# A vision tower on one core: fewer weight bytes, a moved router exponent, more filler matmuls, and an earlier transpose

### What is the reference?

```python
# L0 tokens: 8 overlapping windows of 64x25 pixels per image, step 12
h = gelu(einsum('bnk,kd->bnd', unfold(x), L0_tok_weight) + bias)
...                      # sigmoid attention, routed gelu layer, 8-head attention
# L1_ffn: top 2 of 8 experts, all experts computed and weighted
probs = softmax(xt @ Wr + br); weights = top2(probs) / sum
h1 = gelu(einsum('end,edh->enh', layernorm(xt) * ln_g + ln_b, W1) + b1)
out = (weights * (h1 @ W2 + b2)).sum(experts)
...                      # L2_attn (4 heads, relative positions), L2_ffn (tree of 255 nodes)
# L3_ffn: rotary attention (4 heads), then top 2 of 8 experts
hh = silu(flat @ w1[e].T) * (flat @ w3[e].T)
out = out + weights[:, e:e + 1] * (hh @ w2[e].T)
```

### Which lines change?

The token weight is loaded once, into the lower 64 partitions, and ScalarE and VectorE each copy it into both halves. In the first expert layer ScalarE computes the four Gelus of the first pair of experts ahead of the router's exponent, with a table change on either side. The filler counts change at seven places: 14 to 22 ahead of the token matmuls, 14 to 18 and 0 to 2 around the transposes ahead of the first expert layer, 4 to 2 after its first up projection, and 10 to 17 in each of the two attentions that share `attention4`. In the Silu layer `features3(i + 1)`, the transpose of the gated features, is issued ahead of `up3(i, 1)` and `down3(i - 1)` instead of behind them.

```diff
             def table_for(func):
-                act.activation(table_probe[:, :], table_probe[:, :], func)
+                tables[0] += 1
+                act.activation(table_probe[:, tables[0]:tables[0] + 1], table_probe[:, 0:1], func)
...
-            for group in range(2):
-                act.dma_start(tok_nat[group * PATCH_H:(group + 1) * PATCH_H, :, :], tw).then_inc(sem("tok_w_in"), 16)
+            act.dma_start(tok_nat[0:PATCH_H, :, :], tw).then_inc(sem("tok_w_in"), 16)
...
-            act.wait_ge(sem("tok_w_in"), 32)
-            act.activation(tok_w[:, 0:PATCH_STEP, 0:D], tok_nat[:, 0:PATCH_STEP, :], ACT.Copy)\
-               .then_inc(sem("tok_w_split"), 1)
+            act.wait_ge(sem("tok_w_in"), 16)
+            for group in range(2):
+                act.activation(tok_w[group * PATCH_H:(group + 1) * PATCH_H, 0:PATCH_STEP, 0:D],
+                               tok_nat[0:PATCH_H, 0:PATCH_STEP, :], ACT.Copy).then_inc(sem("tok_w_split"), 1)
...
-            evac(small[:, 0, 0:Q * NE].rearrange("p (q e) -> p q e", q=Q),
-                 small[:, 1, 0:Q * NE].rearrange("p (q e) -> p q e", q=Q), "r1_shifted", 1, "r1_exp", ACT.Exp)
             table_for(ACT.Gelu)
...
             act.wait_ge(sem("f1_bias_ready"), 1)
-            for i in range(NE // 2):
+            gelu1(0)
+            table_for(ACT.Exp)
+            evac(small[:, 0, 0:Q * NE].rearrange("p (q e) -> p q e", q=Q),
+                 small[:, 1, 0:Q * NE].rearrange("p (q e) -> p q e", q=Q), "r1_shifted", 1, "r1_exp", ACT.Exp)
+            table_for(ACT.Gelu)
+            for i in range(1, NE // 2):
                 gelu1(i)
...
-            dve.wait_ge(sem("tok_w_in"), 32)
-            dve.tensor_copy(tok_w[:, 0:PATCH_STEP, D:2 * D], tok_nat[:, PATCH_STEP:2 * PATCH_STEP, :])\
+            dve.wait_ge(sem("tok_w_in"), 16)
+            for group in range(2):
+                dve.tensor_copy(tok_w[group * PATCH_H:(group + 1) * PATCH_H, 0:PATCH_STEP, D:2 * D],
+                                tok_nat[0:PATCH_H, PATCH_STEP:2 * PATCH_STEP, :]).then_inc(sem("tok_w_split"), 1)
+            dve.tensor_copy(tok_nat[PATCH_H:P, PATCH_W - 1, :], tok_nat[0:PATCH_H, PATCH_W - 1, :])\
                .then_inc(sem("tok_w_split"), 1)
...
-            stay_busy(0, 14)
-            pe.wait_ge(sem("tok_w_split"), 2)
+            stay_busy(0, 22)
+            pe.wait_ge(sem("tok_w_split"), 5)
...
-            stay_busy(3, 14)
+            stay_busy(3, 18)
             to_features(xs[3], 2, "x4_ready", "x4_tr")
+            stay_busy(3, 2)
...
             up1(0)
-            stay_busy(0, 4)
+            stay_busy(0, 2)
...
                 pe.wait_ge(sem(values), 1)
-                stay_busy(5, 10)
+                stay_busy(5, 17)
...
             for i in range(1, NE // 2):
+                if i < NE // 2 - 1:
+                    features3(i + 1)
                 up3(i, 1)
                 down3(i - 1)
-                if i < NE // 2 - 1:
-                    features3(i + 1)
```

More of the change, by code:

```diff
@@ L239, in vit_tower @@
         fn = sb("fn", [P, Q, D + 1])
-        table_probe = sb("table_probe", [1, 1])
+        table_probe = sb("table_probe", [1, 32])
         block = ctx.enter_context(nc.Block())
@@ L461, in centre @@
                        .then_inc(sem("centred"), 1)
+            tables = [0]
             def table_for(func):
-                act.activation(table_probe[:, :], table_probe[:, :], func)
+                tables[0] += 1
+                act.activation(table_probe[:, tables[0]:tables[0] + 1], table_probe[:, 0:1], func)
             tw = a["L0_tok_weight"].rearrange("(r c) d -> r c d", c=PATCH_W)
-            for group in range(2):
-                act.dma_start(tok_nat[group * PATCH_H:(group + 1) * PATCH_H, :, :], tw).then_inc(sem("tok_w_in"), 16)
+            act.dma_start(tok_nat[0:PATCH_H, :, :], tw).then_inc(sem("tok_w_in"), 16)
             act.wait_ge(*nth("probe_zeroed"))
             table_for(ACT.Gelu)
-            act.wait_ge(sem("tok_w_in"), 32)
-            act.activation(tok_w[:, 0:PATCH_STEP, 0:D], tok_nat[:, 0:PATCH_STEP, :], ACT.Copy)\
-               .then_inc(sem("tok_w_split"), 1)
+            act.wait_ge(sem("tok_w_in"), 16)
+            for group in range(2):
+                act.activation(tok_w[group * PATCH_H:(group + 1) * PATCH_H, 0:PATCH_STEP, 0:D],
+                               tok_nat[0:PATCH_H, 0:PATCH_STEP, :], ACT.Copy).then_inc(sem("tok_w_split"), 1)
             by_image = lambda ap: ap.rearrange("p (g j) -> p g j", g=GRP)
```

### Where does the old version spend its time?

How to read it: one execution, slowest core, us unless ns; L and a number is a source line. 1 busy time by engine, 2 the same in 40 slices (tenths; PEclk the granted TensorE clock), 3 DMA queues, 4 the chain that set the end, 5 groups by cost and what they waited for, 6 DMA issues and landing times.

```text
span 318.7 us, 4080 instructions
## 1 busy us (share of the span) xinstructions
PE 290.6 (91%) x1530; PEld 171.3 (54%) x1530; DVE 135.2 (42%) x399; ACT 103.0 (32%) x216; POOL 34.8 (11%) x58
## 2 busy tenths in 40 slices
PE   5498998998998999997997999999999999799976
PEld 2463555675764679485554554545465547553322
DVE  3224436577126324374375111223071658445423
ACT  1335552324525453335453111111033010307410
POOL 7001701000010200100100000000042120011300
PEclk9899999999996999999999999999999999999999
DMA  7923189995000000000000000000000000000000
GB/s 167 186 70 84 28 206 164 157 155 73 2 0 0 2 0 3 0 0 2 0 0 2 0 0 0 0 0 0 3 1 0 2 0 0 0 2 0 1 0 17
DMA packets 31886, 10.58 MB, mean 33 GB/s; under 512 B 30434, under 2 KB 31545, under 8 KB 31868
## 3 DMA queue, kind: packets, MB, share of 16 engines
q1 hardware_dynamic: 31436, 9.46, 19.7%
q10 hardware_dynamic: 432, 0.88, 1.1%
HBM read 10.21 MB, written 0.13 MB: 32 GB/s over the span
## 4 chain that ended last, share of the span: by engine, by line
PE 71%; DVE 16%; ACT 4%; DMA 3%; POOL 2%; issue 2%; SPq 0%; DVEq 0%; ACTq 0%
PE bank L1517 17%; PE bank L1388 5%; PE bank L1170 4%; PE bank L1398 3%; DMA region_a<-in_x_dram 3%; PE bank L1626 3%; PE bank L1628 3%; PE bank L1210 2%; PE bank L1352 2%; PE bank L1447 2%; PE bank L1316 2%; POOL rs L409 2%; PE bank L1508 2%; PE bank L1466 2%; ACT region_b L454 1%
## 5 line engine op out<-in xcount | busy, mean ns | idle before, releaser
L1170 PE MATMUL bank<-other_b,ident_b 128*128 128x512 bf16 x267 | 65.4, 389 | 4.0 <-POOL other_b L389 3.3
L1517 PE MATMUL bank<-w2s,region_b 128*128 128x512 f32 (+1 forms) x120 | 54.0, 592 | 0.0
L454 ACT ACTIVATE region_b<-bank 128x512 f32<-128x512 f32 (+4 forms) x45 | 25.1, 567 | 83.4 <-PE bank L1508 48.8
L1170 PEld LDWEIGHTS bank<-other_b,ident_b 128*128 128x128 bf16 x267 | 25.7, 101 | 34.2 <-issue 5.6
L1517 PEld LDWEIGHTS bank<-w2s,region_b 128*128 128x128 f32 x120 | 21.6, 190 | 21.5 <-issue 21.5
L409 POOL TENSOR_TENSOR rs<-var,half_neg 128x4 f32<-128x4 f32 x12 | 12.1, 1010 | 164.7 <-DVE var L714 126.4
L1029 DVE TENSOR_TENSOR region_b<-x,upath 128x512 f32<-128x512 f32 x17 | 11.7, 692 | 38.7 <-PE bank L1508 38.3
L460 ACT ACTIVATE xc<-h,mv 128x64 f32<-128x64 f32 x32 | 8.5, 344 | 27.4 <-DVE var L714 26.9
L454 ACT ACTIVATE region_a<-bank 128x512 f32<-128x512 f32 (+2 forms) x25 | 14.1, 599 | 9.2 <-DVE region_a L1000 2.9
L454 ACT ACTIVATE att_t<-bank 128x512 f32<-128x512 f32 x16 | 9.4, 597 | 14.3 <-PE bank L1352 6.0
L1508 PEld LDWEIGHTS bank<-ident,region_b 128*128 128x128 f32 x68 | 8.3, 141 | 9.5 <-issue 7.4
(11 more groups left out here) (310 smaller groups left out, 422.3 us busy)
## 6 DMA issues: line engine op xcount, KB each, us to landing
w2s<-in_L_ffn_w2s_dram SPq DMA_DIRECT2D x2, 2032.0 KB, 23.6
region_a<-in_x_dram SPq DMA_DIRECT2D x4, 448.0 KB, 10.1
f_w<-in_L_ffn_W_dram SPq DMA_DIRECT2D x4, 256.0 KB, 5.5
region_c<-in_L_tok_weight_dram ACTq DMA_DIRECT2D x2, 400.0 KB, 5.7
w_nat<-in_L_ffn_w_dram SPq DMA_DIRECT2D x2, 256.0 KB
w2e_nat<-in_L_ffn_w_dram SPq DMA_DIRECT2D x1, 340.0 KB
w_end<-in_L_ffn_w_dram SPq DMA_DIRECT2D x2, 84.0 KB
padded<-in_L_attn_Wq_dram SPq DMA_DIRECT2D x1, 128.0 KB
```

What stands on the lines that cost most here:

```text
L454: return act.activation(dst, src, func, **kw).then_inc(sem(done), 1)
L1170: pe.matmul(bank[b][:, :], ident_b[:, :], bc(other_b[:, :], 1, 4), start=True, stop=True)
L1517: last = pe.matmul(bank[4 + q][:, :], z_t[:, s, tok(q)], weights, start=first, stop=final, skip_group_check=True)
```

### What were the times without the change?

| what | value |
|---|---|
| median of 3 runs | 323.88 us (320.69 to 325.03) |
| profiled execution, its own time | 321.47 us |
| its span | 318.7 us |
| TensorE matmul busy | 290.6 us, 91% of the span, 1530 instructions |
| VectorE, ScalarE busy | 135.2 us, 103.0 us |
| chain that ended last | TensorE 71%, VectorE 16%, ScalarE 4%, DMA 3% |
| filler matmuls (line 1170) | 267, 65.4 us, mean 389 ns |
| function table loads of ScalarE | 8, 1283 ns each |
| TensorE's wait ahead of the first token matmul (line 1199) | 3.8 us |
| token weight loads | 2 of 400 KB |

### What happened to the run time?

Run time went down by 2.9%.

The kernel after takes 313.23 us, the median of 4 executions (312.23 to 314.86), against 322.7 us for the kernel before in the same comparison (median of 4): a ratio of 0.9709, 95% interval 0.9623 to 0.9794. Run again later on another chip it took 313.36 us (6 executions) against 321.92 (11): 0.9742, interval 0.9692 to 0.9792. Ratios leave out executions that lie over 1.5% above the fastest of their kernel. The profiled execution took 312.23 us and spans 310.5 us, 8.2 us less than the one of before. The kernel after has 293 filler matmuls against 267; its counts differ at six places, 8 + 4 + 2 - 2 + 7 + 7 = 26 more.

What follows compares the result with a forecast made beforehand. TensorE's own order, busy 91% of the span, was taken to set the end. Terms 1.7 + 3.4 + 1.6 - 0.1 = 6.6 us gave 317.3 us from the median, 314.9 from the profiled execution; predicted 316.5, 8 in 10 within 312.8 to 320.2.

Steps and rivals of the forecast that it cites:

- Token stage: Ahead of and in the first pixel matmuls: less idle time and earlier images give 2.9 us, of which 1.7 us was counted.
- The two terms: Token stage: eight more fillers cover half the idle time, 1.6 us; 400 KB less to read lands images 1.3 us sooner.
- the cut: Token stage, line 1248: waiting for the last small weight leaves some 0.6 us of slack plus the queue's gain; 1.7 us counted.
- Expert layer: First expert stage: router's matmuls save 0.5 us, first up projection takes 2.0 instead of 3.8 us; 3.4 us counted.
- six fillers close the gaps ahead of it: First expert stage: six fillers close the 0.9 and 0.7 us gaps ahead of the clock's fall at about 97.5 us.
- Silu layer: Two copies of 0.7 us, each with TensorE waiting about 0.8 us, move behind matmuls: 1.6 us gained.
- Attention fillers: Seven more fillers in each attention end with the gap they fill and may cost 0.1 us.
- The counter-case: Extra tables and late gates stall the expert loop, clock falls, token gain dies: about 326 us; slower by over 2%, 0.03.

### Why was the prediction nearly right in time, and where its reasons missed?

The prediction was 316.5 us, 8 times in 10 between 312.8 and 320.2, with 0.58 for a gain over 2%. The kernel takes 313.23 us, near the low end, and the ratio to the kernel before is 0.9709 (0.9623 to 0.9794). The sum had been 6.6 us; the two traces lie 8.2 us apart.

**The main cause is two things of nearly equal size.** Work and waits taken off TensorE's path are worth about 4.5 us: the traces give 1.55 us for the images, 0.97 us for the Gelus put first and 1.96 us for the Silu layer's transposes. The rest is TensorE's granted clock, held by the fillers: with all new filler counts and nothing else on the kernel before, it took 318.4 instead of 321.92 us (ratio 0.9888, interval 0.9838 to 0.9937), and its mean granted clock rose from 0.967 to 0.984 up to 0.987 to 1.0. 4.5 and 3.5 make 8.0 of the 8.56 us between the medians of that comparison. The other way round, the kernel after with all filler counts taken back took 318.04 us, or 316.83 without its two longest executions, where the kernel before took 321.51 beside it. So work and waits without the fillers are worth 3.5 to 4.7 us.

**Token stage: foreseen 2.9 us, counted as 1.7, measured 3.2.** The two terms were right in these traces: the images let the first pixel matmul start at 10.15 instead of 11.69 us, and the first 44 pixel matmuls took 2.97 instead of 4.61 us. The step that failed is the cut. It took line 1248 (the transposes of weights) to be held by a small load issued shortly ahead, at 2.3 us a load. That load is issued 1.6 us earlier now, at 32.78 us, and the line runs at 34.19 us with no wait, so the load landed within 1.4 us. The whole 3.2 us went through. Read twice again, the weight put the first pixel matmul at 12.21 us and the time at 315.24 us; the run does not tell its bytes from its second load. The clock's part is not certain either: with 22 fillers and the weight read twice, the clock fell behind 2.05 us of idle time in the traced execution, while two others of the four had mean clocks of 0.999 and 1.0. The Trainium skill, page "DMA: Bandwidth & Descriptors", section "Rules for kernel authors", says of two transfers to disjoint partition halves that they serialize over the same engines; these traces agree in that the loads share them, since with one of the two gone the four image loads are issued in 6.22 us instead of 7.75.

**Expert layer: counted as 3.4 us, measured 3.2, but for a reason that was only partly right.** In the profiled executions 2.2 us is the clock and 1.0 us the order. The clock's part: the router's matmuls took 0.96 instead of 1.49 us, and from the first to the third up projection 9.51 us pass at full clock with the old order, against 11.20 before. The order's part: 8.52 against 9.51 us, and 0.97 us again with the router's exponent alone put back. The step that failed is "six fillers close the gaps ahead of it", as though the gaps by themselves brought the fall. With those fillers taken out of the kernel after, the gaps were 0.88 and 0.68 us again, and the clock held in the execution that was traced; put alone into the kernel before, they left its time at 1.0018 of what it was. So the size came near in part by luck, as it was read from one trace of the kernel before. What pays is the set of fillers, on average over executions, and not one gap in one trace. Which of them decides over a fall was not settled.

**Silu layer: counted as 1.6 us, measured 1.96.** The mechanism was right, the term undersized: two waits of 0.84 us behind ScalarE's copies are gone, 1.68 us. No run put the old order back alone, but from the first gated up projection to the closing transposes 15.66 us pass in all eight traces with the new order, whatever else was changed, and 17.62 to 17.64 us in the three with the old one. The last 0.28 us is in the transposes themselves: with a wait behind each they took 2 x 0.66 us up to their modelled end, and with matmuls behind them they hold up the next up projection by 0.45 and 0.59 us.

**Attention fillers: counted as a cost of 0.1 us, measured as no cost and some use.** The prediction read a clock of 1.00 there from one execution and took the seven fillers for padding. With ten fillers, the gap of 1.6 us was followed by a fall in both attentions of one execution, in one of the two in another, and in neither in two more (one execution each of four kernels); a fall makes eight matmuls of 1.06 us take 1.92. With these fillers alone taken back the kernel took 314.05 against 313.36 us, which the scatter does not separate.

**The counter-case did not come.** It had the two extra function tables and the late gates hold up the expert loop. The tables load at 99.51 and 101.15 us while TensorE multiplies, the gates are there at 104.96 us, and the third expert's down projection, the first to need them, starts at 106.23 us right behind the up projection, with the clock at 1.00.

### What carries over to other kernels?

Look at the granted clock of every execution, not only of the profiled one: a gap that cost nothing there can cost nearly 2 us in the next execution, and fillers are to be judged by the median of many. Close all gaps of a microsecond or so and then measure, since closing those of one stage may show nothing; no filler count tried here kept every execution free of falls. Where an engine copies what TensorE is to read next, put the step that feeds the copy ahead of independent matmuls; here that gain, 1.96 us, was in every trace.

### What did the runs show of the hardware that was not expected?

The same idle time does not always bring the same clock. With 22 fillers ahead of the pixel matmuls, the clock fell behind 1.22 us of waiting in one execution (the 44 matmuls took 4.64 us) and held behind 1.36 us in another (2.96 us). It also fell with no idle time at all. In the kernel before with all new filler counts, TensorE was busy without a break from 103.3 us on, and from 124 to 127 us the granted clock was 0.50; the kernel after with all old counts shows the same at 125 us. So an idle gap is not the only thing that goes before a fall, and fillers cannot be the whole remedy.

The 22 fillers at the start took between 6.22 and 7.17 us in seven executions, although each began at 3.3 us. The first ones follow each other 0.43 us apart and the later ones 0.21, the spacings that fillers have elsewhere at granted clocks of 0.5 and 1.0; how many of them are slow differs. The granted clock of that stretch reads 1.00 all the same, so the mean clocks leave this start out. The Trainium skill, page "TensorE: Matmul & The Clock Gate", section "What's actually happening", says that what the clock gate looks at is free-running and does not start anew with the kernel; the seven times agree with that, and it might explain why fillers shift the share of executions with a fall rather than forbid it. That explanation is argued; no run here set the phase.

A load of 256 bytes issued by the busy queue landed within 1.4 us, where two loads of 16 KB elsewhere in the kernel took 2.3 us (median).
